# Fused attention on one NeuronCore: the next image's transposes are issued one unit earlier in each pair

**Trace summary.** How to read it: one execution, slowest core, us unless ns; L and a number is a source line. 1 busy time by engine, 2 the same in 40 slices (tenths; PEclk the granted TensorE clock), 3 DMA queues, 4 the chain that set the end, 5 groups by cost and what they waited for, 6 DMA issues and landing times. The chain is left out here.

```text
span 1662.5 us, 31828 instructions
## 1 busy us (share of the span) xinstructions
PE 1617.9 (97%) x8212; PEld 814.8 (49%) x8212; DVE 1117.4 (67%) x2249; ACT 958.9 (58%) x1434; POOL 656.1 (39%) x656
## 2 busy tenths in 40 slices
PE   5979999999999999999999999999999999999998
PEld 4434554554454554554444454454444454455454
DVE  5767666666766766666766766666766766666664
ACT  2645656556556556556556565565565565565653
POOL 3523553533444433454433455343354343322120
PEclk8889999999999999999999999999999999999999
DMA  9344554555544655545545555456454465454553
GB/s 306 58 82 91 101 96 85 101 122 120 106 88 86 130 114 99 103 88 119 121 88 107 112 103 116 93 95 130 91 98 91 89 125 102 89 89 88 107 92 80
DMA packets 624007, 174.54 MB, mean 105 GB/s; under 512 B 600304, under 2 KB 622960, under 8 KB 623984
## 3 DMA queue, kind: packets, MB, share of 16 engines
q1 hardware_dynamic: 623984, 174.27, 52.2%
HBM read 16.91 MB, written 8.39 MB: 15 GB/s over the span
## 5 line engine op out<-in xcount | busy, mean ns | idle before, releaser
L399 PE MATMUL ps<-probs_t,x_nat 128*128 128x512 f16 x3072 | 715.3, 379 | 0.0
L350 PE MATMUL ps<-x_turn,q_t 128*128 (+1 forms) x2688 | 650.8, 382 | 28.2 <-DVE row_max L810 14.0
L778 DVE TENSOR_TENSOR wqk<-score,wqk 128x1024 f16<-128x1024 f32 x256 | 316.4, 1236 | 280.5 <-ACT score L633 280.3
L631 ACT ACTIVATE wqk<-score,exp_bias,exp_scale 128x1024 f16<-128x1024 f32 x256 | 316.9, 1238 | 319.4 <-DVE exp_bias L838 319.4
L399 PEld LDWEIGHTS ps<-probs_t,x_nat 128*128 (+1 forms) x3072 | 300.8, 98 | 350.2 <-issue 1.9
L350 PEld LDWEIGHTS ps<-x_turn,q_t 128*128 128x128 f16 x2688 | 263.1, 98 | 339.3 <-issue 22.8
L624 ACT ACTIVATE wqk<-ps 128x512 f32<-128x512 f32 x384 | 225.5, 587 | 334.1 <-PE ps L350 334.1
L987 POOL TENSOR_TENSOR q_s<-q_s 128x256 f32<-128x256 f32 x64 | 51.5, 805 | 852.0 <-ACT q_s L611 851.9
L633 ACT ACTIVATE score<-score,exp_bias,exp_scale 128x1024 f32<-128x1024 f32 x256 | 314.6, 1229 | 0.0
L810 DVE CUSTOM_DVE_ANT_0 score<-wqk,ps 128x512 f32<-128x512 f32 x256 | 175.2, 684 | 98.8 <-ACT wqk L624 58.2
L810 DVE CUSTOM_DVE_ANT_0 score<-wqk,ps,row_max 128x512 f32<-128x512 f32 x256 | 190.6, 745 | 68.1 <-PE ps L350 44.2
(11 more groups left out here) (87 smaller groups left out, 721.0 us busy)
## 6 DMA issues: line engine op xcount, KB each, us to landing
x_res<-in_x_dram SPq DMA_DIRECT2D x8, 1024.0 KB, 6.5
probs_t<-wqk SPq DMA_TRANSPOSE x512, 3.1
out_dram<-x_res SPq DMA_DIRECT2D x7, 1024.0 KB, 4.6
wqk<-in_L_conv_W_qkv_dram SPq DMA_DIRECT2D x4, 512.0 KB, 6.6
x_turn<-in_x_dram SPq DMA_DIRECT2D x2, 1024.0 KB, 12.5
wv<-in_L_conv_W_qkv_dram SPq DMA_DIRECT2D x2, 512.0 KB, 11.0
wo<-in_L_conv_W_out_dram SPq DMA_DIRECT2D x1, 1024.0 KB, 11.3
x_nat<-in_x_dram SPq DMA_DIRECT2D x1, 1024.0 KB, 13.2
```

The costliest lines, as they stand in the source:

```text
L350: mm = pe.matmul(ps[:, bank, :], q_t[:, half, l, left, u * P:(u + 1) * P], x_blocks(k, g, r, n, c), start=(begin and (l, r) == (0, 0)), st ...
L399: mm = pe.matmul(ps[:, Y_BANK + c, :], lhs, probs_t[:, half_of, r, j, :], start=(j == 0 and (l, r) == (0, 0)), stop=(j == JT - 1 and (l, r ...
L631: act.activation(probs_n[:, row, 0, :], score[:, row, :], ACT.Exp, bias=exp_bias[:, row:row + 1], scale=exp_scale[:, half:half + 1]).then_ ...
L778: dve.tensor_tensor(probs_n[:, row, 1, :], score[:, row, :], probs_n[:, row, 0, :], ALU.subtract).then_inc(probs_split, 1)
```

**Old kernel.**

| | before |
|---|---|
| median of 3 runs | 1662.85 us |
| profiled execution, its own time | 1664.28 us |
| span of its profile | 1662.5 us |
| TensorE matmul busy | 1617.9 us (97%) |
| VectorE busy | 1117.4 us (67%) |
| ScalarE busy | 958.9 us (58%) |
| GpSimd busy | 656.1 us (39%) |
| mean granted TensorE clock | 0.988 |

**Reference program.**

```python
def _L0_conv_ref(x, W_qkv, W_out, b_out):        # x: (8, 32, 32, 256) f32, 4 heads of 256
    B, H, W, C = x.shape
    h = W_qkv.shape[1] // (3 * C)
    scale = C ** (-0.5)
    xf = x.reshape(B, -1, C)                      # 8 images of 1024 tokens
    qkv = jnp.einsum('bnc,cd->bnd', xf, W_qkv)
    qkv = qkv.reshape(B, -1, h, 3 * C)
    q, k, v = jnp.split(qkv, 3, axis=-1)
    atten = jnp.einsum('bihd,bjhd->bijh', q, k) * scale
    atten = jax.nn.softmax(atten, axis=2)
    res = jnp.einsum('bijh,bjhd->bihd', atten, v)
    res = res.reshape(B, -1, h * C)
    res = jnp.einsum('bnd,dc->bnc', res, W_out) + b_out
    return (res + xf).reshape(B, H, W, C)
```

**Patch.** In every pair but the first, the two DMAs that turn the quarter are issued ahead of the rows of the third unit, where they were issued behind them. In the first pair nothing moves.

```diff
@@ turn_pair
-                turn_unit(k, 1, 0, later)
-                if prep:
-                    if not later:
-                        sp.wait_ge(maxima_taken, B - FIRST)
-                    turn_quarter(k, i, par)
+                if prep and later:
+                    turn_quarter(k, i, par)
+                turn_unit(k, 1, 0, later)
+                if prep and not later:
+                    sp.wait_ge(maxima_taken, B - FIRST)
+                    turn_quarter(k, i, par)
                 turn_unit(k, 1, 1, later)
```

**Outcome.** About level: a run takes 0.46% less time than it did.

The changed kernel took 1655.46 us (median of 6 runs, 1654.89 to 1657.18) against 1662.86 us for the kernel before (6 runs, 1661.94 to 1663.39). The ratio is 0.9954 with a 95% interval from 0.9944 to 0.9965: 7.4 us less.

The account below looks back on a forecast made before the run. The prediction took TensorE as the bound, with about 7.5 us lost at seven image boundaries, nearly all recoverable: 1662.85 - 7.1 = 1655.8 us, between 1654.3 and 1659.0 us.

Parts of the forecast that it names:

- The bound: Whole run: TensorE sets the time, busy for 97% of the span, without gaps between the seven image boundaries.
- The main cause: Seven image boundaries: TensorE waits for the last quarter's transpose, 6.2 us in 7 waits; issuing it earlier removes this.
- The size: Image boundaries: 1.07 us lost each time, about 7.5 us for seven, nearly all of it to be gained.
- what might be given back: SyncE's queue: a possible delay of the third unit's rows; 7.1 us of the 7.5 us was counted as gain.
- The rows behind the quarter: Third unit's rows in SyncE's queue: go out almost as before; tightest at an image's first quarter, both about 1081.4 us.
- The rival: All 28 pairs: quarter delays rows, 0.4 us reaches TensorE each time, 11 us more against 7 less, 1667 us; slower: 0.03.

**Why the prediction was right.**

**The bound.** The prediction said that TensorE sets the time and runs without a gap except at the seven image boundaries. The trace agrees: from 1000 to 1400 us of the changed kernel it is busy for all 400 us, and the time fell by what its gaps had cost.

**The main cause.** The measured 7.4 us are TensorE's wait at the start of images two to eight for the two transposes of that image's last quarter, which SyncE issued too late, behind the rows of the third unit. It was 6.2 us in 7 waits before and is zero after. With only the fourth quarter of each image moved (7 quarters of 27) the kernel took 0.9956 of the time before (interval 0.9943 to 0.9970), as with the whole change (0.9954); with only the other 20 moved it took 1.0000 (0.9991 to 1.0009), and the wait was still 6.1 us in 7. The traces say it more sharply: counted from the same matmuls at about 114 us to the end, the run took 1548.4 us before and with the 20 moved, and 1541.0 us with the 7 moved and with the whole change. So the move matters only in the pair whose quarter is waited for next.

**The size.** The prediction counted 1.07 us for each boundary, from one boundary's start times, and so 7.5 us; it took off 0.4 us for what might be given back, and said 1655.8 us. Measured boundary by boundary, the loss was 0.71 us at the first and 1.05 to 1.25 us at the others, 7.4 us in all, and nothing was given back: 1655.46 us. That one boundary could stand for seven is partly luck, as the first lay far below it and most others above it. The gap was read from start times, and not from the wait listed at it, and this was worth 1.2 us: the listed wait is 0.17 us shorter than the lost time at each boundary.

**The rows behind the quarter.** The third unit's rows now stand in SyncE's queue behind the quarter. The prediction said that they would go out almost when they did before, since even in the tightest pair, the one with an image's first quarter, SyncE ends the quarter's two issues as ScalarE ends the row. In the ordinary pair this held: the high part was ready at 1025.53 us and its transpose was issued at 1025.79 us. In the pair with an image's first quarter it was ready at 1074.80 us and issued at 1075.83 us, about 0.8 us later than it would have been. This is the one small miss: the two issues were counted as 2 x 1.26 us from the moment when GpSimd has the quarter, and from there (1071.12 + 1.16 = 1072.28 us) to the row's issue it is 3.55 us. GpSimd and ScalarE in the changed kernel:

```profile
1071.12 1.16 POOL L1058 TENSOR_TENSOR x_nat<-stage,x_nat 128x512 f32 x1 [0.19 <-POOL x_nat L1055]
...
1073.56 1.24 ACT L632 ACTIVATE wqk<-score,exp_bias,exp_scale 128x1024 f16<-128x1024 f32 x1 [1.70 <-DVE exp_bias L839]
```

TensorE never waited for it. With two more transposes ahead of the quarter in each pair, which held the rows up by another microsecond, the kernel took 1655.82 us, the same.

**The rival.** The way to the other side was a delay of the rows that reaches TensorE with 0.4 us in each pair, 1667 us. The measured 1655.46 us refutes it, and so does the run with two more transposes, where the rows go out later still.

The profiled spans fell by 8.8 us rather than 7.4. The other 1.4 us had arisen by 114 us, in code that didn't change, and goes with the clock of the first 35 us: the same twelve matmuls took 4.72 us in one execution and 2.75 us in the other. With only the fourth quarter moved, the runs fell into two groups by the mean clock: 1654.6 and 1655.0 us at a mean clock of 0.990, and 1656.6 to 1657.2 us at 0.988. Why the clock of these first microseconds differs stays open.

**What to carry to other kernels.**

When the engine that sets the time is busy for 97% of the span, list its waits by their number: seven waits and seven boundaries name the transfer at once. The gain is the sum of the gaps between start times, and it is complete only if the transfer can be issued earlier by more than the gap; here 2.37 us of lead between issue and need had to become 3.4 or more, and the place one unit earlier gave 14.8. In a queue that issues in order, put the transfer with the nearest deadline first, and check that what moves behind it has that much slack.

**What the runs showed of the hardware.**

A pause of TensorE costs more than its length once it is long enough to bring the clock down. In the kernel before, pauses of about one microsecond left the granted clock at 1.00, and the six matmuls behind them took their usual 1.30 us. With the quarter held up by two more transposes, the pauses were about four microseconds, the clock behind them was 0.50 (1.2 GHz), and the seven pauses of 28.7 us cost 12.8 us more in slow matmuls. The Trainium skill, on the page "TensorE: Matmul & The Clock Gate", Part 1, "The HAM clock gate", names 1.2 and 2.4 GHz as the two levels and makes the level depend on how busy the array has been lately; the trace agrees with both levels, 0.50 and 1.00. At these boundaries no pause between 1.3 and 3.8 us was tried.

The slow stretch behind the pause wasn't the same each time: the twelve matmuls that follow the six took about 3.8 us at three boundaries and about 2.7 us at the four others, though the pauses were nearly alike. The three are those behind the longest pauses (listed as 3.96, 3.98 and 4.03 us, against 3.79 to 3.93 us at the others); they are also every second boundary, and no run separates the two.

Issuing a transposing DMA of a row or a quarter kept SyncE for 1.23 to 1.26 us (medians), and a quarter's landed 3.1 to 3.4 us after its issue in the kernels before and after; in the old order with two more in front of it, 3.2 to 3.8 us.
